# Edge counts by source tile, and layer 3's product with them on VectorE

## What was changed

The table is laid out as [lane, source tile, target node]. Slots in PSUM lie 128 columns apart, four to a bank, so a window has 15 units instead of 19 and a block five windows instead of four. ScalarE's copy sorts each window by source tile, and the kept part is read back the same way. In `gat_dense` all reads of `counts` become rows without gaps; the Relu on ScalarE goes away; the clamp becomes a minimum inside VectorE's new `weigh`, which also takes over GpSimd's product; GpSimd does nothing there any more. VectorE's order is written anew.

```diff
-BANK_SLOTS, WINDOW_BANKS = 5, 4
+SLOT_COLS = P
+BANK_SLOTS, WINDOW_BANKS = 512 // SLOT_COLS, 4
...
-BLOCK_WINDOWS = 4
+BLOCK_WINDOWS = 5
...
-                step(dve.tensor_scalar(place[0:1, :, :], slot[0:1, :, :], float(COUNT_COLS), None, ALU.mult))
-                for n in range(1, WINDOW_BANKS):
-                    step(dve.tensor_scalar(over[0:1, :, :], slot[0:1, :, :], float(n * BANK_SLOTS),
-                                           float(512 - BANK_SLOTS * COUNT_COLS), ALU.is_ge, ALU.mult))
-                    step(dve.tensor_tensor(place[0:1, :, :], place[0:1, :, :], over[0:1, :, :], ALU.add))
-                step(dve.tensor_copy(places[0:1, :, 0:WINDOW_UNITS], place[0:1, :, :]))
+                step(dve.tensor_scalar(places[0:1, :, 0:WINDOW_UNITS], slot[0:1, :, :], float(SLOT_COLS), None, ALU.mult))
...
-        stage = ph.sb("count_stage", [P, 2, BLOCK_SLOTS * C])
+        stage = ph.sb("count_stage", [P, 2, TILES, BLOCK_SLOTS * E])
...
-                        kept = stage[:, (w - 1) // BLOCK_WINDOWS % 2, :]
-                        at = nc.snap(regs[U], min_val=0, max_val=(BLOCK_SLOTS - 1) * C)
-                        ins = pe.matmul(flat[:, 0:C], k.ident[:, :], kept[:, bass.ds(at, C)], start=False, stop=False)
+                        at = nc.snap(regs[U], min_val=0, max_val=(BLOCK_SLOTS - 1) * E)
+                        kept = stage[:, (w - 1) // BLOCK_WINDOWS % 2, :, bass.ds(at, E)].rearrange("p s e -> p e s")
+                        ins = pe.matmul(flat[:, 0:C], k.ident[:, :], kept, start=False, stop=False)
...
-                    act.activation(out, window_ps[w % 2][:, :, 0:BANK_SLOTS * C], ACT.Copy).then_inc(evicted, 1)
+                    out = stage[:, b % 2, :, bass.ds(at, WINDOW_SLOTS * E)].rearrange("p s (g e) -> p s g e", e=E)
+                    counted = window_ps[w % 2][:, :, :].rearrange("p b (g c) -> p (b g) c", c=SLOT_COLS)[:, :, 0:C]
+                    act.activation(out, counted.rearrange("p g (e s) -> p s g e", s=TILES), ACT.Copy).then_inc(evicted, 1)
...
-                    sp.dma_start(k.counts[:, bass.ds(at, slots * C)], stage[:, b % 2, 0:slots * C]).then_inc(stored, 16)
+                    sp.dma_start(k.counts[:, :, bass.ds(at, slots * E)], stage[:, b % 2, :, 0:slots * E]).then_inc(stored, 16)
...
         def from_source(g, s):
-            n = spans[g][1]
-            return counts[:, g % STORES, 0:n * P * TILES].rearrange("p (e s) -> p e s", s=TILES)[:, :, s]
+            return counts[:, g % STORES, s, 0:spans[g][1] * P]
...
-                        pool.tensor_tensor(weights[:, f % RING, 0:n * P], powers[:, f % RING, 0:n * P],
-                                           from_source(g, s), ALU.mult).then_inc(weighted, 1)
...
-                        act.activation(mine, mine, ACT.Relu, bias=minus_low[:, s:s + 1], scale=-1.0).then_inc(sunk, 1)
-                        act.wait_ge(sunk, f + 1)
-                        act.activation(mine, mine, ACT.Exp, scale=-1.0).then_inc(raised, 1)
+                        act.activation(mine, mine, ACT.Exp, bias=low_scores[:, s:s + 1]).then_inc(raised, 1)
...
+                def weigh(g, s):
+                    n = spans[g][1]
+                    f = number(g, s)
+                    dve.wait_ge(raised, f + 1)
+                    if f >= RING:
+                        dve.wait_ge(summed, f - RING + 1)
+                    dve.scalar_tensor_tensor(weights[:, f % RING, 0:n * P], powers[:, f % RING, 0:n * P], 2.0,
+                                             from_source(g, s), ALU.min, ALU.mult).then_inc(weighted, 1)
...
+                lift(0, 0)
                 for g in range(len(spans)):
...
-                        lift(g, s)
-                        if s == 4 and g:
-                            finish(g - 1)
+                        if s + 1 < TILES:
+                            lift(g, s + 1)
...
+                        if s + 1 == TILES and more:
+                            lift(g + 1, 0)
+                        weigh(g, s)
+                        if s == 1 and g:
+                            finish(g - 1)
```

More of the change, by code:

```diff
@@ L402, in count_units @@
         group, slot = inner.sb("group", [1, 1 + N]), inner.sb("slot", [1, WINDOWS, WINDOW_UNITS])
-        place, over = inner.sb("place", [1, WINDOWS, WINDOW_UNITS]), inner.sb("over", [1, WINDOWS, WINDOW_UNITS])
         base, block = inner.sb("base", [1, padded]), inner.sb("block_base", [1, 1 + BLOCKS])
@@ L494, in _ @@
                 for rows in (offset, carry):
-                    step(dve.tensor_scalar(rows[0:1, :, :], rows[0:1, :, :], 0.0, float(COUNT_COLS), ALU.max, ALU.mult))
+                    step(dve.tensor_scalar(rows[0:1, :, :], rows[0:1, :, :], 0.0, float(NODES_EACH), ALU.max, ALU.mult))
                 step(dve.tensor_copy(evicts[0:1, :], offset[0:1, :, :].rearrange("o b j -> o (b j)")))
@@ L498, in _ @@
                                      carry[0:1, :, :].rearrange("o b j -> o (b j)")[:, 0:WINDOWS]))
-                step(dve.tensor_scalar(block[0:1, :], block[0:1, :], float(COUNT_COLS), None, ALU.mult))
+                step(dve.tensor_scalar(block[0:1, :], block[0:1, :], float(NODES_EACH), None, ALU.mult))
                 step(dve.tensor_copy(bases[0:1, :], block[0:1, 1:]))
@@ L522, in count_edges @@
     nc = k.nc
-    U, C = WINDOW_UNITS, COUNT_COLS
-    k.counts = nc.dram_tensor("edge_counts", [P, COUNT_GROUPS * C], F32, kind="Internal").ap()
+    U, C, E = WINDOW_UNITS, COUNT_COLS, NODES_EACH
+    k.counts = nc.dram_tensor("edge_counts", [P, TILES, COUNT_NODES], F32, kind="Internal").ap()
     with k.phase() as ph:
@@ L541, in _ @@
                 pool.memset(none[:, :], 0.0).then_inc(made, 1)
-                pool.memset(stage[:, :, :], 0.0).then_inc(made, 1)
+                pool.memset(stage[:, :, :, :], 0.0).then_inc(made, 1)
             @block.vector
@@ L596, in _ @@
                         act.wait_ge(evicted, w)
-                    at = nc.snap(regs[j], min_val=0, max_val=(BLOCK_SLOTS - WINDOW_SLOTS) * C)
-                    out = stage[:, b % 2, bass.ds(at, WINDOW_SLOTS * C)].rearrange("p (n c) -> p n c", n=WINDOW_BANKS)
-                    act.activation(out, window_ps[w % 2][:, :, 0:BANK_SLOTS * C], ACT.Copy).then_inc(evicted, 1)
+                    at = nc.snap(regs[j], min_val=0, max_val=(BLOCK_SLOTS - WINDOW_SLOTS) * E)
+                    out = stage[:, b % 2, :, bass.ds(at, WINDOW_SLOTS * E)].rearrange("p s (g e) -> p s g e", e=E)
+                    counted = window_ps[w % 2][:, :, :].rearrange("p b (g c) -> p (b g) c", c=SLOT_COLS)[:, :, 0:C]
+                    act.activation(out, counted.rearrange("p g (e s) -> p s g e", s=TILES), ACT.Copy).then_inc(evicted, 1)
             @block.sync
@@ L3228, in gat_dense @@
     with k.phase() as ph:
-        counts = ph.sb("counts", [P, STORES, SPAN * TILES])
+        counts = ph.sb("counts", [P, STORES, TILES, SPAN])
         ones, bias = ph.sb("ones", [P, P]), ph.sb("bias", [P, D])
-        minus_low, most, unit_scores = (ph.sb(n, [P, TILES]) for n in ("minus_low", "most_scores", "unit_scores"))
+        low_scores, most, unit_scores = (ph.sb(n, [P, TILES]) for n in ("low_scores", "most_scores", "unit_scores"))
         outer, widest, wide = ph.sb("outer", [P, 2]), ph.sb("widest", [2, 1]), ph.sb("wide", [2, 2])
@@ L3266, in _ @@
                         sp.wait_ge(weighted, number(g - STORES + 1, 0))
-                    width = n * P * TILES
-                    sp.dma_start(counts[:, g % STORES, 0:width], k.counts[:, t * P * TILES:t * P * TILES + width]
-                                 ).then_inc(counts_in[g % STORES], 16)
+                    sp.dma_start(counts[:, g % STORES, :, 0:n * P], k.counts[:, :, t * P:(t + n) * P]).then_inc(counts_in[g % STORES], 16)
                     if g == 0:
@@ L3276, in _ @@
                 pool.memset(ones[:, :], 1.0).then_inc(made, 1)
-                for g, (t, n) in enumerate(spans):
-                    for s in range(TILES):
-                        f = number(g, s)
-                        if s == 0:
-                            pool.wait_ge(looped, g + 1)
-                        pool.wait_ge(raised, f + 1)
-                        if f >= RING:
-                            pool.wait_ge(summed, f - RING + 1)
-                        pool.tensor_tensor(weights[:, f % RING, 0:n * P], powers[:, f % RING, 0:n * P],
-                                           from_source(g, s), ALU.mult).then_inc(weighted, 1)
             @block.scalar
@@ L3356, in with_loops @@
                     for j in range(n):
-                        own = counts[:, g % STORES, (j * P) * TILES:(j + 1) * P * TILES].rearrange(
-                            "p (e s) -> p e s", s=TILES)[:, :, t + j]
+                        own = counts[:, g % STORES, t + j, j * P:(j + 1) * P]
                         ins = dve.tensor_tensor(own, own, k.ident[:, :], ALU.add)
                     step(ins)
-                    dve.sem_inc(looped, 1)
                 def compare(g, s):
```

(1 more changed line is left out.)

12 lines of the change are left out of this document (5 added, 7 removed).

## The computation

```python
h = x @ W.T
e = leaky_relu((h @ a_src)[src] + (h @ a_dst)[dst], 0.2)
m = segment_max(e, dst)
p = exp(e - m[dst])
alpha = p / segment_sum(p, dst)[dst]
out = segment_sum(h[src] * alpha[:, None], dst)
x = x + relu(out + bias)          # inside x + L3_gnn(layernorm(x))
```

## The kernel as it stood

| | us |
|---|---|
| median of 3 runs | 8133.61 (8131.6 to 8137.62) |
| the profiled execution | 8121.98 |
| its span | 8120.0 |
| busy in the span: TensorE, VectorE, ScalarE, GpSimd | 6033.5, 4726.4, 3065.0, 3727.2 |
| count of edges, from its first zero product to the first instruction of the next stage | 402.55 to 853.87 |
| layer 3's attention, from the first load of counts to the last result | 6880.4 to 7476.6 |

### One profiled run, no edit

One profiled execution on the slowest core, in us unless ns is written; L12 is line 12 of the kernel. 1 busy time (PEld: TensorE's weight loads), 2 busy tenths in 40 slices (PEclk: granted clock), 3 DMA queues, 4 the chain that ended last, 5 costly groups with the idle time before them and its releaser, 6 DMA issues. The chain is left out here.

```text
span 8120.0 us, 121925 instructions
## 1 busy us (share of the span) xinstructions
PE 6033.5 (74%) x30649; PEld 4330.8 (53%) x30650; DVE 4726.4 (58%) x10301; ACT 3065.0 (38%) x8108; POOL 3727.2 (46%) x3178
## 2 busy tenths in 40 slices
PE   7388666666662877888888587888885896566998
PEld 5166444444442444555554574666664785445666
DVE  7555433333334455888885426999996213886333
ACT  0033344444441234555552322554543232344333
POOL 1100388888882033777771243777771221454000
PEclk9855788888885888999998698999997998888999
DMA  3044699999995047777772344777772433110000
GB/s 155 31 176 195 171 189 186 190 191 189 190 185 143 3 169 278 229 229 232 229 232 63 99 146 140 235 237 237 238 237 48 155 110 110 82 73 22 8 12 20
DMA packets 575882, 1230.87 MB, mean 152 GB/s; under 512 B 93515, under 2 KB 378109, under 8 KB 559620
## 3 DMA queue, kind: packets, MB, share of 16 engines
q0 software_dynamic: 276016, 679.29, 33.6%
q1 hardware_dynamic: 292916, 540.37, 20.1%
q10 hardware_dynamic: 6560, 6.55, 0.3%
HBM read 902.62 MB, written 323.24 MB: 151 GB/s over the span
## 5 line engine op out<-in xcount | busy, mean ns | idle before, releaser
L2266 POOL DMA_INDIRECT rows<-l_kv,index_staged x1708 | 1724.6, 1010 | 704.7 <-issue 496.3
L1293 POOL DMA_INDIRECT gcn_sums<-out,target x806 | 1304.6, 1619 | 283.7 <-issue 161.4
L2379 PE MATMUL sum<-messages,hot 128*128 128x260 f32 (+1 forms) x3416 | 953.1, 408 | 52.1 <-issue 24.1
L2355 PE MATMUL q<-queries,spread 128*128 x5136 | 711.0, 284 | 135.9 <-DVE rows L2516 89.0
L2325 ACT ACTIVATE messages<-rows,messages 128x64 f32<-128x64 f32 (+1 forms) x3392 | 774.3, 323 | 0.0
L1313 PE MATMUL g<-same,hot 128*128 128x128 f32 x1612 | 316.4, 372 | 522.8 <-DVEq L1371 489.9
L2379 PEld LDWEIGHTS sum<-messages,hot 128*128 128x128 f32 x3416 | 606.7, 195 | 154.9 <-issue 72.4
L2355 PEld LDWEIGHTS q<-queries,spread 128*128 128x128 bf16 x5136 | 484.6, 101 | 327.1 <-issue 224.0
L2516 DVE TENSOR_TENSOR rows<-q,rows 128x512 f32<-128x512 f32 x854 | 573.0, 684 | 146.3 <-DMA rows<-l_kv,index_staged 145.2
L1313 PEld LDWEIGHTS g<-same,hot 128*128 128x128 f32 x1612 | 288.6, 276 | 619.6 <-issue 568.4
L1364 DVE TENSOR_SCALAR before<-before 128x13 f32<-128x13 f32 x62 | 11.0, 178 | 883.8 <-DMA gcn_sums<-out,target 883.2
(11 more groups left out here) (547 smaller groups left out, 11834.0 us busy)
## 6 DMA issues: line engine op xcount, KB each, us to landing
window<-gcn_rows SPq DMA_DIRECT2D x806, 128.0 KB
edge_counts<-count_stage SPq DMA_DIRECT2D x21, 3850.0 KB
rel<-slot_rel SPq DMA_DIRECT2D x218, 256.0 KB, 4.6
src_row<-in_src_row SPq DMA_DIRECT2D x62, 832.0 KB, 7.2
counts<-edge_counts SPq DMA_DIRECT2D x8, 4800.0 KB, 14.0
first_part<-in_L_ffn_first SPq DMA_DIRECT2D x32, 1030.0 KB
rows<-l_kv,index_staged POOLq DMA_INDIRECT x1708, 3.8
edge_attr<-in_attr SPq DMA_DIRECT2D x124, 208.0 KB
```

What stands on the lines that cost most here:

```text
L1293: pool.indirect_dma_start(out=copies[m], out_offset=bass.IndirectOffsetOnAxis(ap=target[:, u, j:j + 1], axis=0), in_=out[:, u, j, :], in_o ...
L2266: pool.indirect_dma_start(out=rows[:, u * 2 + n, j, :], out_offset=None, in_=table, in_offset=bass.IndirectOffsetOnAxis(ap=staged[:, u, n ...
L2355: ins = pe.matmul(q_ps[g % QUERY_BANKS][:, r, :], spread[:, t[1] * 2 + n, g * RUN % U + r, :], qs[:, bass.ds(tile, 1), m, :], start=m == 0 ...
L2379: ins = pe.matmul(sum_ps[g % 2][:, 0:W], hot[:, n, j, :], messages[:, n, j, :, :].rearrange("p h d -> p (h d)"), start=r == 0, stop=r == R ...
```

## On the chip

Run time went down by 1.4%.

Median 8017.1 us (8013.0 to 8021.1) against 8132.6 us (8122.4 to 8137.6) for the kernel before: ratio 0.986, 95% interval 0.9842 to 0.9877, so 1.4% faster, 115.5 us between the medians. The forecast was 8033 and -101. The profiled execution of the changed kernel took 8013.0 us (span 8010.8), 109.2 us of span less than the one before.

| stretch | before | after | difference | forecast |
|---|---|---|---|---|
| start to first zero product of the count | 402.6 | 389.8 | -12.8 | -10 |
| count, to the next stage's first instruction | 451.3 | 483.2 | +31.9 | +20 |
| unchanged stages, to the first load of counts | 6026.5 | 6037.5 | +11.0 | 0 |
| layer 3's attention up to its first lift | 43.1 | 37.2 | -5.9 | -6 |
| eight spans, first lift to the last span's first lift | 529.4 | 396.7 | -132.7 | -103 |

What follows compares the result with a forecast made beforehand. VectorE's queue bounds layer 3, TensorE's chain the count of edges. Layer 3 -111, count +20, ahead of the count -10 give -101: 8021 against the profiled 8122, 8033 us as a median, range 7988 to 8095.

Steps and rivals of the forecast that it cites:

- I price all 76 at the lift's 0.53 us: Layer 3, full span: VectorE's 25 lifts, 25 weighs, 25 compares and a join cost 0.53 us each, 40.3 us.
- I take 7.5, 60 us in all: Layer 3: VectorE's two gaps per span, for rows and turned maxima, shrink from 11.1 to 7.5 us, 60 in all.
- The Relu costs nothing to lose: Layer 3: removing ScalarE's Relu changes no time, because ScalarE waited; nothing booked.
- Ahead of the loop and behind it: Layer 3: 23 compares ahead of the first lift save 6 us; the last span gains 2 us.
- rival 1: Count: ScalarE's copy of a window is slow, 2.7 us, giving 8083 us in all; chance 0.18.
- The 5 us for the kept part: Count: the kept part, read 304 words apart, costs 0.05 us more per window, 5 us.
- I take one per block, 33 us: Count: one register load per block, slowed beside a store, costs 1.5 us; 22 blocks, 33 us.
- Ahead of the count, -10: Before the count: six one-partition operations go and a cast is merged, all on VectorE's chain, -10 us.
- 2: Layer 3: the weigh runs at half rate, +78 us, 8111 us in all; chance 0.03.
- 3: Layer 3: rows without gaps do not help the compares, +52 and 6 us, 8091 in all; chance 0.05.
- 4: Layer 3: TensorE becomes the bound at its slow pace, layer 3 gains nothing, about 8136 us; chance 0.05.
- 5: Count: chained stores of 3200 small packets take about 35 us each, 770 us in place of 456, 8347; chance 0.04.

Runs made afterwards that it cites:

- e1: The changed kernel's count and counts layout, with layer 3 divided as before (Relu on ScalarE, product on GpSimd): 8065.7 us, ratio 0.992; eight spans 444.0 us.
- e2: The count and layout of the kernel before, with layer 3 divided as in the change (VectorE makes the product): 8125.9 us, ratio 0.9992; eight spans 521.9 us.
- e4: The changed kernel with the weigh's clamp value 2.0 taken from an SBUF column instead of a constant: 8029.3 us; eight spans 408.3 us.
- e3: The changed kernel with the Relu put back in front of the exponent on ScalarE: 8023.0 us; eight spans 402.2 us.
- e6: The changed kernel with five units to a bank again (19 new units a window, 85 windows), layout by source tile kept: 7996.1 us, ratio 0.9838.
- e8: The changed kernel storing only 12 of 25 source tiles per block, table incomplete, so only the count is read: 429.8 us.
- e9: The changed kernel with a window's 16 places loaded in two halves of 8, one behind the previous window's unit products: 8015.7 us; count 462.5 us.
- e10: The changed kernel with five units to a bank and the 20 places loaded as 10 and 10: 8240.2 us, ratio 1.013; count 667.7 us.

## Afterwards

### Why the prediction was right

**What bounds the kernel.** Right. VectorE's queue set layer 3's pace, and still does; in the count it is TensorE's chain with its register loads.

**Layer 3, forecast -111, measured -142.** The mechanism stands: without GpSimd no operation is long, and 40 of the 133 us come only with both parts of the change (e1, e2). Three terms of the sum were mis-sized, all in one direction. "I price all 76 at the lift's 0.53 us" is right for lift and compare, and 0.06 too much for each of 200 weighs, 12 us; e4 shows that the SBUF column, which the lift has and the weigh has not, is the difference. The two compares a span with one input run at 0.33. "I take 7.5, 60 us in all" for the gaps: they are 34.1 + 13.9 = 48, another 12. Loops, `lower` and `finish` hold the few remaining us. The work came to 396.7 - 48 = 349, not 366.

**"The Relu costs nothing to lose."** Nearly: without it the kernel gains about 5.5 us (e3), where nothing was booked.

**Ahead of the loop and behind it.** -5.9 and -3.3 against -6 and -2. The first load of 3200 pieces was waited for 12.2 us where 10.9 before, inside the 3 allowed.

**The count, forecast +20, measured +31.9.** "A window costs 1.25 + 15 x 0.175 = 3.87 us": exact. "ScalarE's copy of 1600 values is 1.5 us": 1.505, and in e6 2000 values read 25 words apart take 1.84, as their neighbours did before, so reading 25 words apart costs ScalarE nothing that shows, and rival 1 is dead. By the rule of the Trainium skill, Advanced Engine Details and Errata, Memory Cachelines, the copy should have been near the upper bound of 2.7, and the trace does not agree. The 5 us for the kept part read with gaps were 0 (its product takes 0.59 in both layouts). The step that failed is "I take one per block, 33 us": there are two. The longer load costs its window 1.7 us, near the 1.5 of the sum. The shorter one, 2.3 us, was left out, and costs 0.7: it starts 2.1 us into a window of 3.87. Before, 40 of the 85 loads were slow too, but 20 of them, of 2.1 to 2.2 us, just fitted into a window of 4.57; so the earlier trace rows show only the 20 stalls of the longer ones. The windows are 48.4 us late in all, of which TensorE's idle time shows 42, inside the bounds of 0 and 99. "The last block's store is bigger, the last but one long done: 0" was 3.5 us: from the last copy's end to the next stage it is 14.45 us, where it was 10.95. From window to window this closes: 107 x 3.87 and 48.4 make 463 us, and 5.6 from the last window's start to the end of its copy the 468.8.

**Ahead of the count, -10.** The changed operations of `count_units` gave -10.5; 1.7 were there ahead of them already, where nothing was changed, and 0.6 came between them and the first zero product.

**The other rivals.** 2: the weigh takes 0.47 us for 384 float32 columns and 0.20 for 128, that is 1.05 ns a column, where half rate would have made it 0.9 us. (The rival's 0.375 us should be 0.36 by the prediction's 0.94 ns a column, 75 us in place of 78.) The rule of the Trainium skill, Vector Engine (DVE) Microarchitecture Reference, Points that are easy to get wrong, does not hold for this form in this trace. 3: the layout is worth 85 us by itself (e1), the largest part of the change. 4: TensorE waits 77 us for weighs in the stage, so it is not the bound; over the eight spans its granted clock rose as a mean from 0.90 to 0.94 of 2.4 GHz, while its waits for the product fell from 179 to 74 us. 5: a store lands 425.7 - 411.2 = 14.5 us after its issue, inside a block of 19.3; SyncE, not ScalarE, waits.

**The sum.** -111 + 20 - 10 against -142 + 32 - 13: layer 3's surplus of 31 paid for the count's 12 and for the scatter of the stages between. So part of how close 8033 comes to 8017 is luck: the errors had opposite signs.

### What to carry to other kernels

Where VectorE and GpSimd both work on operands in SBUF, as here, the recorded time of an operation can hold waiting for the other; find its price where the other is silent, and use the pitch between starts. Lay data out for the engine that reads it many times, even if the writer packs worse: here 30 us of windows bought 85 to 133 us of reads. Before a load on a queue is moved earlier, see what it will block there. When a stretch gets shorter, ask what it used to hide: here the window of 4.57 us hid a load that the one of 3.87 does not.

### What the runs showed of the hardware

- TensorE's register loads slow down two- to threefold while DMA engines carry a store (1.1 to 3.6 us for 16 places), and only then (all 108 loads of the changed kernel; fewer and shorter with half the store, e8).
- The time of such a load is not proportional to its size: 0.59 us for 8 places, 1.08 or 2.40 for 10, 1.10 for 16, 1.36 for 20 (e9, e10).
- On VectorE a constant in place of an SBUF column saves 0.06 us of 0.53 at 384 columns (e4); a lift takes 1.35 us in place of 0.60 when it starts during GpSimd's product (e1); reading 25 words apart costs a two-input operation about 0.3 us (863 against 547 ns, e2).
- ScalarE copies from PSUM in an order over lanes, source tiles, banks, slots and nodes, 25 words from one value to the next, at the price of neighbours: 1.84 us for 2000 values (e6, and before).
